# Experts stage: output product with stationary weights, summed over all experts in PSUM, gates multiplied in ahead of it

### What is the reference?

```python
def _expert_stack(x, W1, b1, W2, b2):
    h = gelu(einsum('btd,edf->ebtf', x, W1) + b1[:, None, None, :], approximate=False)
    return einsum('ebtf,efd->ebtd', h, W2) + b2[:, None, None, :]
shared_enc = _expert_stack(x, sW1, sb1, sW2, sb2).sum(0)
weights = softmax(x @ gW + gb, axis=-1)
topv, topi = top_k(weights, 3)
gated = (one_hot(topi, 15) * topv[..., None]).sum(axis=-2)
router_out = _expert_stack(x, rW1, rb1, rW2, rb2)
router_enc = einsum('ebtd,bte->btd', router_out, gated)
return shared_enc + router_enc + x
```

### What was edited?

`w2` is now the stationary operand of the output product, and `hT` is streamed, 512 tokens at a time. The results, output channels on partitions, are summed over the two halves of the hidden size and over all 17 experts in four PSUM banks (`acc`). Since the gate of a token can't be multiplied in behind that sum, VectorE multiplies `hT` of the 15 routed experts by the gates first; for that the gates are turned, stored to DRAM, and loaded again for each expert as a copy on all 128 partitions (1 MB each). The hidden product's two PSUM buffers have one bank each, gelu works on 512 tokens, and the TensorE order alternates one hidden matmul of expert e with one output matmul of expert e-1. The product of gates and `b2` is added to `acc` behind the first step; the turning of the gates moves from the end of the block to its beginning; at the end the sum is copied to SBUF, turned back by TensorE, and added to `xn`. The loops over experts are unrolled, and semaphore increments that nothing waits for are dropped here and in other blocks.

```diff
-def experts(nc, whole, d, ident, u, xn, columns, gate_out, consts, mb):
...
+def experts(nc, whole, d, ident, u, xn, columns, gate_out, consts, mb, gates_scr):
...
         hT = c.sb("e_hT", [P, 2, 2, TOK])
+        g_rep = c.sb("e_g_rep", [P, 2, TOK])
...
-        gates = c.sb("e_gates", [P, A, TILES])
         gates_tok = c.sb("e_gates_tok", [P, TILES, A])
-        gT = hT[0:A, 1, 0, :]
-        ph = c.ps("e_ph", [P, 2, SEQ])
-        py = c.ps("e_py", [P, 2, HALF])
+        gT = g_rep[0:A, 1, :]
+        total_T = hT[:, A % 2, 0, :]
+        ph = c.ps("e_ph", [P, 2, HALF])
+        acc = c.ps("e_acc", [P, N, HALF])
         pg = c.ps("e_pg", [P, 2, HALF])
         block = st.enter_context(nc.Block())
...
+        cut = lambda n: slice(n * HALF, (n + 1) * HALF)
+        half_units = 2 * N
...
+            def load_w2(e):
+                sp.wait_ge(s["o_ready"], e - 1)
+                sp.dma_start(w2[:, e % 2, :, :], d["experts_w2"][e]).then_inc(w2_loaded[e % 2], 16)
+
+            def load_gates(e):
+                sp.wait_ge(s["g_stored"], 16)
+                if e == 3:
+                    sp.wait_ge(s["b2_added"], 1)
+                if e >= 4:
+                    sp.wait_ge(s["weighed"], N * (e - 2 - SHARED + 1))
+                sp.dma_start(g_rep[:, e % 2, :], gates_scr[e].partition_broadcast(P)).then_inc(g_loaded[e % 2], 16)
+
+            def loads_behind(step):
+                if step + 2 < A:
+                    load_w1(step + 2)
+                if 2 <= step + 1 < A:
+                    load_w2(step + 1)
+                if 3 <= step + 2 < A:
+                    load_gates(step + 2)
+
+            loads_behind(0)
+            sp.wait_ge(s["g_copied"], N)
+            sp.dma_start(gates_scr[:, :], gT).then_inc(s["g_stored"], 16)
+            load_gates(2)
+            loads_behind(1)
+            loads_behind(2)
+            loads_behind(3)
...
-        def hidden(pe, e, par, uses):
-
-            pe.wait_ge(w1_loaded[par], uses * 16)
-            for u in range(4):
-                m, half = u // 2, u % 2
-                pe.wait_ge(s["h_done"], e * 4 + (u + 1))
-                for j in range(2):
-                    at = half * SEQ + j * HALF
-                    mm = pe.matmul(ph[:, u % 2, j * HALF:(j + 1) * HALF], w1[:, par, m * P:(m + 1) * P], columns(at, HALF),
-                                   start=True, stop=True)
-                mm.then_inc(s["h_ready"], 1)
-
-        def output(pe, e, par, uses):
-
-            pe.wait_ge(w2_loaded[par], uses * 16)
-            pe.wait_ge(s["h_done"], e * 4 + 6)
-            for r in range(4):
-                pe.wait_ge(s["y_read"], e * 16 + (4 * r + 12))
-                for t in range(4 * r, 4 * r + 4):
-                    for k in range(2):
-                        mm = pe.matmul(py[:, r % 2, t % 4 * P:(t % 4 + 1) * P], hT[:, par, k, t * P:(t + 1) * P],
-                                       w2[:, par, k, :], start=(k == 0), stop=(k == 1))
-                mm.then_inc(s["y_ready"], 1)
...
+            def hidden(e, i):
+
+                n, m = i // 2, i % 2
+                if i == 0:
+                    pe.wait_ge(w1_loaded[e % 2], 16 * (e // 2 + 1))
+                if half_units * e + i >= 2:
+                    pe.wait_ge(s["h_done"], half_units * e + i - 1)
+                pe.matmul(ph[:, i % 2, :], w1[:, e % 2, m * P:(m + 1) * P], columns(n * HALF, HALF),
+                          start=True, stop=True).then_inc(s["h_ready"], 1)
+
+            def output(e, i):
+
+                n, k = i // 2, i % 2
+                if i == 0:
+                    pe.wait_ge(w2_loaded[e % 2], 16 * (e // 2 + 1))
+                if k == 0 and e < SHARED:
+                    pe.wait_ge(s["h_done"], half_units * e + i + 2)
+                if k == 0 and e >= SHARED:
+                    pe.wait_ge(s["weighed"], N * (e - SHARED) + n + 1)
+                mm = pe.matmul(acc[:, n, :], w2[:, e % 2, k, :], hT[:, e % 2, k, cut(n)], start=(e == 0 and k == 0), stop=(k == 1),
+                               skip_group_check=True)
+                if e == A - 1 and k == 1:
+                    mm.then_inc(s["acc_done"], 1)
+                elif i == half_units - 1:
+                    mm.then_inc(s["o_ready"], 1)
+
+            def step(e):
+                for i in range(half_units):
+                    hidden(e, i)
+                    output(e - 1, i)
+
...
             first_input(pe, mb, u, pg, 0)
             pe.wait_ge(s["gate_step"], 1)
             first_input(pe, mb, u, pg, 1)
-            hidden(pe, 0, 0, 1)
+            for i in range(half_units):
+                hidden(0, i)
             first_input(pe, mb, u, pg, 2)
             first_input(pe, mb, u, pg, 3)
-            hidden(pe, 1, 1, 1)
-            output(pe, 0, 0, 1)
-            hidden(pe, 2, 0, 2)
-            first_rows(pe, mb, pg)
-            output(pe, 1, 1, 1)
-            hidden(pe, 3, 1, 2)
-            first_delta(pe, mb, pg, 0)
-            first_delta(pe, mb, pg, 1)
-            output(pe, 2, 0, 2)
-            hidden(pe, 4, 0, 3)
-            first_delta(pe, mb, pg, 2)
-            first_delta(pe, mb, pg, 3)
-            output(pe, 3, 1, 2)
-            with pe.Fori(2, (A - 1) // 2) as i:
-                hidden(pe, i * 2 + 1, 1, i + 1)
-                output(pe, i * 2, 0, i + 1)
-                hidden(pe, i * 2 + 2, 0, i + 2)
-                output(pe, i * 2 + 1, 1, i + 1)
             pe.wait_ge(s["gated"], 1)
-            for n in range(TILES // 4):
+            pe.wait_ge(mb["pre_read"], mb["step"]["xi", 0, 3] + 1)
+            for n in range(N):
                 if n >= 2:
                     pe.wait_ge(s["g_copied"], n - 1)
                 for t in range(4 * n, 4 * n + 4):
                     mm = pe.transpose(pg[0:A, n % 2, t % 4 * P:(t % 4 + 1) * P], gates_tok[:, t, :], ident[:, :])
                 mm.then_inc(s["g_turned"], 1)
-            output(pe, A - 1, 0, (A + 1) // 2)
-            pe.wait_ge(s["g_copied"], TILES // 4)
+            step(1)
+            pe.wait_ge(s["g_copied"], N)
             pe.wait_ge(s["b_loaded"], 32)
-            for n in range(TILES // 4):
+            for n in range(N):
+                mm = pe.matmul(acc[:, n, :], b2[:, :], gT[:, cut(n)], start=False, stop=True, skip_group_check=True)
+            mm.then_inc(s["b2_added"], 1)
+            step(2)
+            first_rows(pe, mb, pg)
+            step(3)
+            first_delta(pe, mb, pg, 0)
+            first_delta(pe, mb, pg, 1)
+            step(4)
+            first_delta(pe, mb, pg, 2)
+            first_delta(pe, mb, pg, 3)
+            for e in range(5, A):
+                step(e)
+            for i in range(half_units):
+                output(A - 1, i)
+            pe.wait_ge(mb["pre_read"], mb["step"]["dt", 0, 3] + 1)
+            for n in range(N):
+                pe.wait_ge(s["acc_copied"], n + 1)
                 if n >= 2:
                     pe.wait_ge(s["acc_ready"], n - 1)
                 for t in range(4 * n, 4 * n + 4):
-                    mm = pe.matmul(pg[:, n % 2, t % 4 * P:(t % 4 + 1) * P], gT[:, t * P:(t + 1) * P], b2[:, :], start=True, stop=True)
-                mm.then_inc(s["b2_ready"], 1)
+                    mm = pe.transpose(pg[:, n % 2, t % 4 * P:(t % 4 + 1) * P], total_T[:, t * P:(t + 1) * P], ident[:, :])
+                mm.then_inc(s["acc_turned"], 1)
...
         @block.scalar
         def _(act):
-            act.sem_inc(s["h_done"], 2)
+            def activate(e):
+                for i in range(half_units):
+                    n, m = i // 2, i % 2
+                    if i == 0 and e >= 2:
+                        act.wait_ge(s["o_ready"], e - 1)
+                    act.wait_ge(s["h_ready"], half_units * e + i + 1)
+                    act.activation(hT[:, e % 2, m, cut(n)], ph[:, i % 2, :], ACT.Gelu, bias=b1[:, e, m:m + 1]).then_inc(s["h_done"], 1)
+
...
-            first(0, 0)
+            activate(0)
             copy_input(act, mb, pg, 2)
             copy_input(act, mb, pg, 3)
-            first(1, 1)
+            for n in range(N):
+                act.wait_ge(s["g_turned"], n + 1)
+                act.activation(gT[:, cut(n)], pg[0:A, n % 2, :], ACT.Copy).then_inc(s["g_copied"], 1)
+            activate(1)
             activate_input(act, mb, 0)
-            act.wait_ge(s["y_ready"], 4)
-            first(2, 0)
+            activate(2)
...
             copy_delta(act, mb, pg, 2)
             copy_delta(act, mb, pg, 3)
             softplus(act, mb, 0)
-            act.wait_ge(s["y_ready"], 16)
-            first(5, 1)
-            with act.Fori(3, (A - 1) // 2) as i:
-                for par in range(2):
-                    for u in range(4):
-                        m, half = u // 2, u % 2
-                        if u == 0:
-                            act.wait_ge(s["y_ready"], i * 8 + 4 * (par - 1))
-                        act.wait_ge(s["h_ready"], i * 8 + (4 * par + u + 1))
-                        act.sem_inc(s["begun"], 1)
```

(130 more changed lines are left out.)

5 lines of the change are left out of this document (removed).

### Where does the old version spend its time?

The page is one execution under the profiler, slowest core; times in us unless marked ns, Lnnn a source line. Parts: engine busy times, 40 slices in busy tenths (PEclk is TensorE's granted clock), DMA queues, the critical chain, the costliest instruction groups (busy, mean ns, idle before and its releaser), DMA issues. The chain is left out here.

```text
span 1763.5 us, 22765 instructions
## 1 busy us (share of the span) xinstructions
PE 1332.7 (76%) x7408; PEld 586.4 (33%) x7408; DVE 1333.7 (76%) x1757; ACT 905.8 (51%) x938; POOL 881.6 (50%) x488
## 2 busy tenths in 40 slices
PE   5668999999999699999967474774748567485433
PEld 3233333333333556677732121211212122121101
DVE  7586777777770522333389999999999999999997
ACT  3205565665567244333357475664746657375432
POOL 6410000000000100200078989989899998989984
PEclk9898999999999799999987686877869677796756
DMA  5540101220000000322013523335253342622420
GB/s 192 145 82 17 37 8 29 35 35 1 1 2 1 23 9 13 117 79 81 9 59 122 226 75 137 147 127 210 74 196 109 138 178 87 247 71 104 165 83 12
DMA packets 58254, 153.67 MB, mean 87 GB/s; under 512 B 8949, under 2 KB 18726, under 8 KB 57878
## 3 DMA queue, kind: packets, MB, share of 16 engines
q1 hardware_dynamic: 58186, 152.80, 26.4%
HBM read 127.80 MB, written 24.77 MB: 87 GB/s over the span
## 5 line engine op out<-in xcount | busy, mean ns | idle before, releaser
L1715 POOL TENSOR_TENSOR xn<-m_du_rep,m_b_rep 128x1024 f32<-128x1024 f32 x171 | 401.3, 2361 | 185.0 <-POOLq L862 175.0
L1666 ACT ACTIVATE m_decay<-m_delta_rep,m_neg_a 128x1024 f32<-128x1024 f32 x256 | 285.5, 1117 | 312.7 <-DVE m_prod L1803 274.8
L1544 PE MATMUL m_y<-m_prod,area 128*32 128x512 f32 x1024 | 178.8, 833 | 229.5 <-DVE m_prod L1803 229.5
L643 ACT ACTIVATE c_probs<-c_pst 128x1024 f32<-128x1024 f32 x256 | 262.2, 1024 | 166.6 <-PE c_pst L532 166.6
L1788 DVE TENSOR_TENSOR_SCAN m_decay<-m_decay,xn 128x1024 f32<-128x1024 f32 x128 | 292.4, 2284 | 0.8 <-POOL xn L1715 0.7
L1803 DVE TENSOR_TENSOR m_prod<-m_decay,m_c_rep 128x1024 f32<-128x1024 f32 x192 | 234.9, 1223 | 32.0 <-PE m_y L1544 11.4
L672 DVE CUSTOM_DVE_ANT_0 c_junk<-c_pmax,area 128x512 bf16<-128x512 f32 x256 | 176.9, 691 | 94.7 <-PE c_pmax L485 86.3
L485 PE MATMUL c_pmax<-c_kpack,c_qpack 114*128 (+1 forms) x512 | 195.8, 388 | 22.1 <-DVE c_mx L672 15.3
L1715 POOL TENSOR_TENSOR early<-m_du_rep,m_b_rep 128x1024 f32<-128x1024 f32 x85 | 200.3, 2357 | 5.5 <-DVE m_decay L1788 5.4
L1105 DVE SCALAR_TENSOR_TENSOR gate<-e_py,e_gates,gate 128x128 f32<-128x128 f32 x256 | 72.1, 344 | 157.8 <-PE e_py L936 157.8
L675 DVE TENSOR_REDUCE c_mx<-c_pmax 128x1 f32<-128x512 f32 x256 | 176.2, 690 | 8.0 <-PE c_pmax L485 7.0
(11 more groups left out here) (187 smaller groups left out, 1684.5 us busy)
## 6 DMA issues: line engine op xcount, KB each, us to landing
m_delta_rep<-delta_scr SPq DMA_DIRECT2D x64, 512.0 KB, 6.2
m_du_rep<-du_scr SPq DMA_DIRECT2D x64, 512.0 KB, 7.0
m_b_rep<-bc_scr SPq DMA_DIRECT2D x32, 512.0 KB, 4.7
m_c_rep<-bc_scr SPq DMA_DIRECT2D x32, 512.0 KB, 5.6
delta_scr<-m_delta SPq DMA_DIRECT2D x16, 512.0 KB, 2.6
du_scr<-m_soft SPq DMA_DIRECT2D x16, 512.0 KB, 3.0
c_qpack<-parts_scr SPq DMA_DIRECT2D x72, 64.0 KB
c_kpack<-parts_scr SPq DMA_DIRECT2D x72, 64.0 KB
```

What stands on the lines that cost most here:

```text
L643: act.activation(probs[:, j % 8, :], pst[:, j % 2, :], ACT.Exp).then_inc(s["exp_done"], 1)
L1544: mm = pe.matmul(y[D_PER * j:D_PER * (j + 1), cut(n)], ysel[:, :], prod[:, (QUADS * Q + j) % RING_P, cut(n)], start=False, stop=True, skip ...
L1666: act.activation(decay[:, U % 2, :], delta_rep[:, r, :], ACT.Exp, scale=neg_a[:, K // BATCH % 2, p:p + 1]).then_inc(s["exp_done"], 1)
L1715: pool.tensor_tensor(drive[U % 3], du_rep[:, r, :], b_rep[:, sg, :], ALU.mult).then_inc(s["drive_done"], 1)
```

### What were the times without the change?

| what | value |
|---|---|
| median of 3 runs | 1767.39 us (1763.82 to 1770.83) |
| profiled execution | 1765.43 us, its span 1763.5 us |
| TensorE busy over the span | 1332.7 us (76%) |
| VectorE busy | 1333.7 us (76%) |
| ScalarE busy | 905.8 us (51%) |
| GpSimd busy | 881.6 us (50%) |
| experts: first hidden product to last gelu/silu of the block | 626.12 to 889.91 us |
| TensorE between 730 and 850 us | busy 120.00 of 120.00 us, granted clock 1.00 |
| VectorE between 760 and 790 us | busy 10.24 of 30.00 us |
| ScalarE between 760 and 790 us | busy 8.92 of 30.00 us |
| VectorE's product of 128x1024 elements, both inputs in SBUF (mamba, L1803) | 1223 ns |

### What was predicted before the run?

The prediction took the steady experts stage to be bound by TensorE, at 14.01 us an expert. Its terms, -4.6 +6 +3.4 +3 -0.3 -2, gave about +5.5 us: 1772 us, range 1763 to 1781 us.

### Faster or slower?

The kernel now needs 0.54% more time.

The changed kernel took 1775.84 us (median of 6 runs, 1772.59 to 1777.88) where the kernel before took 1765.28 us on the same chip (6 runs, 1758.48 to 1770.83): a ratio of 1.0054 with a 95% interval of 1.003 to 1.0078. It is slower, by about 10 us. In a second session (10 runs against 13) it took 1773.84 us against 1766.09 us, a ratio of 1.0041 (1.002 to 1.0063).

The account below looks back on a forecast made before the run.

Parts of the forecast that it names:

- output product with 512 columns at the pace of the hidden one, 17 experts: Experts stage: 16 wide passes cost 6.87 us like the hidden product, saving 0.27 us an expert, 4.6 us over 17.
- softplus no longer covered: At the softplus, TensorE has only about 3.4 us of work ahead; its stall grows from 0.8 to about 7 us: +6 us.
- bias product in mid-stage: In the middle of the experts stage, the bias product becomes four wide matmuls on TensorE's path: +3.4 us.
- first expert without an output product, gates' transposes wait: Stage start: first expert has no output product woven in and awaits a table load; gates' transposes await a copy: about +3 us.
- end of the stage: transposes for the bias product: At the stage's end, sixteen transposes of about 4.5 us replace the bias product's 4.8 us there: -0.3 us.
- small stalls that vanish: Small stalls of the kernel before, their places not named, were to disappear: about -2 us.
- The strongest way to the other side that was named: Softplus and start-up stalls mostly covered after all, wide passes keeping their pace: the time would be about 1761 us.

### Why was the prediction right in direction and range, and where its terms missed?

The forecast was 1772 us (1763 to 1781), about 5 us slower, from six terms. The measured time is 1775.84 us, 10.6 us above the kernel before in its own session and 7.8 us in a second one; 8.3 us are seen in the trace, in the experts stage (from its first hidden matmul to the next block). **The main cause of the measured outcome is one wait: while ScalarE computes the mamba layer's softplus, TensorE now loses 6.63 us standing, and its next matmuls run at half clock, which costs another 2.44 us.** The same place cost 1.09 us before. Two kernels show it. With the one step at the softplus put back into the old order the stage took 265.6 us instead of 272.5 us, and the whole kernel 1767.8 us, no slower than the kernel before, which took 1769.0 us beside it (ratio 0.9998). With the softplus left out the stage took 263.4 us, 9.1 us less, while in the kernel before the same removal took at most 1.7 us off it.

Term by term, with what the trace has for each (us, from start to start of the matmuls):

| step of the prediction | forecast | measured |
|---|---|---|
| output product with 512 columns at the pace of the hidden one, 17 experts | -4.6 | -4.74 (13.74 instead of 14.01 us an expert, and 0.1 us beside the mamba products) |
| softplus no longer covered | +6 | +7.98 (6.63 lost standing + 2.44 at half clock - 1.09 before) |
| bias product in mid-stage | +3.4 | +5.52 (3.63 + 1.89 at half clock) |
| first expert without an output product, gates' transposes wait | +3 | +2.70 (first hidden product 8.57 us, 6.90 before; 1.03 us of waiting ahead of the transposes) |
| end of the stage: transposes for the bias product | -0.3 | -1.91 (4.64 us from the end of the output product to the next block, 6.55 before) |
| small stalls that vanish | -2 | -1.20 (third expert's hidden product took 8.07 us before, 6.87 us without its stall) |
| sum | +5.5 | +8.35, against 8.34 between the marks |

The total came within 3 us of the trace in part by luck: the softplus and the bias product together were set 4.1 us too low, and the end of the stage was set 1.6 us too high. The likeliest outcome named was a change of less than 0.5% (chance 0.64). The first session lies just outside it (ratio 1.0054, where slower by over 0.5% had 0.28), the second inside (1.0041).

- That the output product gains almost nothing, because it streams as many columns as before and its weight loads were already hidden, was right. 68 us of weight load busy time went for 4.6 us.
- That the four multiplies by the gates and the 1 MB of gates an expert lie off the path was right: TensorE waited for a multiply once, for 0.2 us. With all hidden matmuls of an expert taken ahead of all its output matmuls, and the gate loads and multiplies kept, the stall shrank from 6.46 us to 1.31 us.
- That alternating one hidden with one output matmul leaves TensorE too little work ahead of a busy ScalarE was right, and the wait itself was forecast within half a microsecond (7 us in all, 6.63 us measured). Mis-sized was what follows from it: the forecast priced a stall at its own length and every matmul behind it at full clock. The granted clock fell to 0.50 (1.2 GHz) in the stall, and three matmuls took 5.02 us instead of 2.58 us. That the low clock belonged to the stall is shown: with a stall of 1.32 us there (one step in the old order), or none (no softplus), it stayed at 1.00. The Trainium skill, "TensorE: Matmul & The Clock Gate", section "HAM oscillation — how this bites in real kernels", describes this: a wait between bursts of matmuls puts the array back to its lower clock, and the next burst starts cold. The trace agrees, with 0.53 as the mean clock of the 5.1 us behind the stall.
- The bias product of gates and `b2` was forecast at 3.4 us and took 3.63 us; another 1.89 us went at half clock in the step behind it, with no idle time there. With the product left out, those slow passes were gone. It also covered 1.87 us of another wait, for ScalarE's silu and the table loads around it, so that leaving it out gained only 3.6 us.
- The end was mis-sized the other way: 4.5 us were set down for sixteen transposes, near the 4.81 us that the bias product's 32 passes took there before. The transposes took one pass each, and the last of the 16 passes began 2.5 us after the first.
- The strongest way to the other side that was named, that the stalls would be covered after all and the time be 1761 us, did not occur. Covering the softplus stall alone would not have led there either: with the one step in the old order the stage was still 1.5 us longer than before, and the kernel took 1767.8 us beside 1769.0 us, not 6 us less.

### What carries over to other kernels?

When an engine's busy time falls, ask first whether that time lay on the path: here weight loads beside full matmuls could be dropped for almost nothing. When products are woven together and PSUM buffers are halved to make room for an accumulator, go through the order of work once more at each place where the engine that empties the buffers has something long to do, and count how many microseconds of work the producer has left there; put the work that needs no buffer right behind the point at which the buffers fill, and weave everywhere else. Here that brought the time back to that of the kernel before, and not below it. Price a stall of TensorE with the slower matmuls behind it: here 2.4 us on top of 6.6 us, while stalls of 1.3 to 1.7 us were followed by no slow ones.

### What did the runs show of the hardware that was not expected?

- TensorE's clock also fell where it had not been idle. Behind the bias product, whose stationary operand has 17 rows, it was 0.50 from 664.2 to 667.6 us with PE busy for all 3.40 us. It did so in all five traces with the product at this place, and not without the product, although PE then stood 1.71 us. The gate load that runs at the same time (DMA share 0.87, 308 GB/s) does not explain it, as the clock was 1.00 from 716 to 718 us with more (0.98, 393 GB/s). In the kernel before, with the product at the end and in narrower matmuls, it fell in the first trace (0.74 from 886 to 888 us) and stayed at 1.00 in the one without the softplus. Whether the few rows are the reason was not tried; shorter products with 8 rows (four passes, at 696.35 and 712.19 us) left the clock at 1.00.
- A float32 transpose of 128x128 takes one pass where a float32 matmul takes two:

```profile
L1009 PE MATMUL e_pg<-ident,e_hT x16: 272/273/301, 894.9 to 897.4; 128*128 128x128 f32 x16
```

- VectorE's multiply of two SBUF operands was slowed beside GpSimd in one place and not in another. In the experts it takes 1.22 us (median of 60), but 3.12 us, and up to 3.40 us, while GpSimd adds and multiplies what the softplus gave:

```profile
L1106 DVE TENSOR_TENSOR e_hT<-e_hT,e_g_rep x60: 1224/1224/3398, 668.6 to 888.1; 128x1024 f32<-128x1024 f32 x60
...
L1798 DVE TENSOR_TENSOR m_prod<-m_decay,m_c_rep 128x1024 f32<-128x1024 f32 x192 | 234.8, 1223 | 31.9 <-PE m_y L1539 12.1
```

  The mamba product of the same size, also with two SBUF inputs, has a mean of 1223 ns with GpSimd busy for about nine tenths of that time. The Trainium skill, "SBUF — State Buffer", section "Who interferes with whom", says that a VectorE instruction with two SBUF inputs contends with a GpSimd one that reads SBUF, and calls the port pair that they share an exclusive lock. The first place agrees: the multiply of 3.12 us began at 724.90 us, and a GpSimd addition ran until 726.93 us; a wait for its end and the usual 1.22 us would make 3.25 us (an estimate from these figures). The second does not, and there the measurement decides: in the kernel before such a product began at 897.43 us, 0.25 us after a GpSimd product of 2.34 us had begun, and took 1.23 us. What tells the two apart stays open. The slow multiplies cost almost nothing here, as PE waited for a multiply once, for 0.2 us.
- The exponential and the logarithm of the softplus each have a table load of 1.28 us ahead of them, and the gelu a third. The Trainium skill, "ScalarE: Activation LUTs", section "Table sets: the hidden batching unit", names a set that holds both functions, which would need no load between the two; the trace shows one at 719.01 us, and it lies within the stall of PE. Such a set was not tried.
